# Four-layer tower on one core: the front of the next pass's graph attention made in the second and third layer, and three reorders

**Profiler page.** One profiled execution on the slowest core, in us unless ns is written; L12 is line 12 of the kernel. 1 busy time (PEld: TensorE's weight loads), 2 busy tenths in 40 slices (PEclk: granted clock), 3 DMA queues, 4 the chain that ended last, 5 costly groups with the idle time before them and its releaser, 6 DMA issues.

```text
span 1201.4 us, 21115 instructions
## 1 busy us (share of the span) xinstructions
PE 1094.5 (91%) x8153; PEld 789.1 (66%) x8153; DVE 768.7 (64%) x2886; ACT 519.9 (43%) x1394; POOL 153.8 (13%) x152
## 2 busy tenths in 40 slices
PE   5899999899899999899889999989989999989987
PEld 4767665677558766576656776666756866657664
DVE  6868677446666678454565777735565767944565
ACT  4824288222543259421442338721253327922144
POOL 1000340001001170000001044000100116000010
PEclk8999999999999999999999999999999999999999
DMA  8005000000001300000000500000000310000000
GB/s 217 2 1 111 1 2 2 1 1 1 1 6 43 68 1 2 1 2 1 1 1 6 110 1 1 1 1 1 1 1 5 71 41 1 1 1 1 1 1 5
DMA packets 6720, 21.49 MB, mean 18 GB/s; under 512 B 3474, under 2 KB 4307, under 8 KB 4828
## 3 DMA queue, kind: packets, MB, share of 16 engines
q1 hardware_dynamic: 6620, 20.15, 7.4%
HBM read 19.10 MB, written 1.05 MB: 17 GB/s over the span
## 4 chain that ended last, share of the span: by engine, by line
PE 61%; DVE 24%; ACT 6%; POOL 6%; issue 2%; DMA 1%; SPq 0%; POOLq 0%; DVEq 0%
PE ps L443 46%; PE ps L447 14%; POOL rstd L408 5%; DVE att L1980 2%; ACT pr L1167 1%; DVE parts L1478 1%; DVE qT L1980 1%; ACT pr L1141 1%; DMA vecs<-in_vecs 1%; DVE xc L1892 1%; DVE mv L1482 1%; ACT pT L1102 1%; DVE xn L1517 1%; DVE att L1778 1%; DVE pT L1829 1%
## 5 line engine op out<-in xcount | busy, mean ns | idle before, releaser
L443 PE MATMUL ps<-pack_early 128*128 128x128 f32 x1952 | 254.2, 281 | 0.2
L443 PEld LDWEIGHTS ps<-pack_early 128*128 128x128 f32 x1952 | 234.2, 194 | 15.1 <-issue 13.4
L408 POOL TENSOR_TENSOR rstd<-st,half 128x2 f32<-128x2 f32 x96 | 69.5, 738 | 943.8 <-DVE st L1485 826.1
L1141 ACT ACTIVATE pr<-ps,nb,exs 128x128 f32<-128x128 f32 (+1 forms) x256 | 127.2, 513 | 8.9 <-DVE nb L1585 8.9
L447 PE MATMUL ps<-pack_early,pr 128*128 128x128 f32 x536 | 81.0, 286 | 15.3 <-DVE pr L1595 7.4
L447 PEld LDWEIGHTS ps<-pack_early,pr 128*128 128x128 f32 x536 | 58.6, 143 | 43.4 <-DVE pr L1595 14.8
L1121 ACT ACTIVATE xT<-ps 64x256 f32<-64x256 f32 (+1 forms) x56 | 21.3, 380 | 143.8 <-PE ps L447 143.7
L1582 DVE TENSOR_REDUCE mx<-ps 128x2 f32<-128x256 f32 (+1 forms) x128 | 65.4, 553 | 25.1 <-PE ps L443 12.7
L443 PE MATMUL ps<-pack_late,xT 128*128 128x64 f32 (+4 forms) x288 | 62.8, 348 | 3.9 <-DVE sm L1786 3.7
L1595 DVE TENSOR_SCALAR pr<-pr,rr 128x128 f32<-128x128 f32 (+1 forms) x256 | 64.6, 316 | 2.3
L443 PE MATMUL ps<-kT,qT 64*128 64x128 f32 (+1 forms) x512 | 61.5, 360 | 0.0
(11 more groups left out here) (335 smaller groups left out, 1994.7 us busy)
## 6 DMA issues: line engine op xcount, KB each, us to landing
att<-prob_by_expert SPq DMA_DIRECT2D x16, 512.0 KB, 8.0
qT<-prob_by_expert SPq DMA_DIRECT2D x8, 512.0 KB, 13.3
pack_late<-in_late SPq DMA_DIRECT2D x1, 2752.0 KB
pack_early<-in_early SPq DMA_DIRECT2D x1, 704.5 KB, 8.1
w<-in_late SPq DMA_DIRECT2D x2, 340.0 KB
pack_early<-in_early SPq DMA_DIRECT2D x1, 544.0 KB
att<-in_ids SPq DMA_DIRECT2D x1, 512.0 KB
prob_by_expert<-prT SPq DMA_DIRECT2D x4, 128.0 KB, 2.2
```

The lines of the kernel that those rows point to most:

```text
L408: nc.gpsimd.tensor_tensor(rstd[c][:, 0:2], st[c][:, 2, 0:2], half[:, 0:1].to_broadcast([P, 2]), ALU.pow).then_inc(rstd_ready, 1)
L443: return nc.tensor.matmul(o, l, r, start=start, stop=stop, **k)
L1141: last = a(pr[c][:, 3 * P * e + at:3 * P * e + at + wd], bank(c, e)[:, at:at + wd], ACT.Exp, bias=nb[c][:, 2 * t + e:2 * t + e + 1], scale ...
```

**Old kernel.**

- measured time, median of 3: 1199.86 us (1199.22 to 1203.72)
- profiled execution, own time: 1203.26 us
- its span: 1201.4 us
- TensorE, busy: 1094.5 us (91%), of which products of the identity (line 443, f32, 128x128, 1952 of them) 254.2 us
- VectorE, ScalarE, GpSimd, busy: 768.7 us, 519.9 us, 153.8 us
- chain that ended last: TensorE 61%, VectorE 24%, ScalarE 6%, GpSimd 6%
- granted TensorE clock, mean: 0.983

**Reference program.**

```python
h = tok(ids)                                    # depends on the token id alone (64 ids): a table
h = h + L0_graph_attention(layernorm(h))        # 8 heads, mask from the edges
h = h + L0_lattice(layernorm(h))                # 64 experts, 6 a token, a 64x64 matrix each
h = h + L1_attention(layernorm(h))              # 16 heads, band of 128
h = h + L1_experts(layernorm(h))                # 32 experts, 1 a token
h = h + L2_attention(layernorm(h))              # 1 head, causal
h = h + L2_experts(layernorm(h))                # 8 experts, 1 a token, capacity counted over all sequences
h = h + L3_attention(layernorm(h))
h = h + L3_block(layernorm(h))                  # causal attention and 8 gated experts, 2 a token
# L0_graph_attention
scores = einsum('bnhd,bmhd->bhnm', q, k) * scale
w = softmax(where(mask, scores, -inf))
out = einsum('bhnm,bmhd->bnhd', w, v) @ Wo + bo
```

**Modification.** For passes after the first, the counts of the graph attention are made during the L1 experts (the code numbers the layers L0 to L3), the scores, maximum, subtraction and exponential of the first sequence around the L2 attention, and those of the second sequence in the L2 experts. What is left at the start of a pass is the product for the row counts, the table rows, and the multiplication. The one-hot rows are made in the L1 experts. The buffer `sm`, which now holds them from L2 to the end of the pass, is replaced there by `zb` and a part of `att`. Beside it: the powers for the L1 attention's scales are ordered by sequence, and its maxima stand ahead of the wait for them; the bias products of the lattice's output stand ahead of the copy that the other products wait for; in the L1 experts the hidden units of the second sequence stand behind the turns of the selection; in the L2 experts the divisions stand behind the product with the mask. Counts of `hold` are changed in several places (left out below for the most part).

```diff
@@ -429,8 +430,8 @@
...
                         add_turned(1, 0)
-                        for t in TILES:
-                            for c in CH:
+                        for c in CH:
+                            for t in TILES:
                                 q_scales(t, c, 0, 4)
@@ -650,8 +654,6 @@
...
                     if s == 0:
-                        if c == 0:
-                            hold(2, 2)
                         pe.wait_ge(q_sq, due(q_sq, 5 + c))
@@ -733,40 +735,55 @@
...
-            for i in range(PASSES):
-
-                for c in CH:
-                    pe.wait_ge(hotT_ready, due(hotT_ready, c + 1))
-                    pe.wait_ge(hot_ready, due(hot_ready, c + 1))
-                    if i == 0 and c == 1:
+            def graph_counts(ahead):
+
+                for c in CH:
+                    pe.wait_ge(hotT_ready, due(hotT_ready, c + 1, ahead))
+                    pe.wait_ge(hot_ready, due(hot_ready, c + 1, ahead))
+                    if ahead == 0 and c == 1:
                         pe.wait_ge(fold_copied, 1)
...
                     last.then_inc(a0_counts, 1)
-                    if c == 0 and i > 0:
-                        sequences_out()
-                    for t in TILES:
-                        mm(bank(c, t), hotT[c][:, t * P:(t + 1) * P], score_tab[:].rearrange("p a b -> p (a b)"),
-                           start=True, stop=False)
-                    if i > 0:
-                        pe.wait_ge(closed, due(closed, 0))
-                    for t in TILES:
-                        mm(bank(c, 2)[:, t * P:(t + 1) * P], hotT[c][0:D, t * P:(t + 1) * P],
-                           tabs[:].rearrange("p a b -> p (a b)"))
-                    pe.wait_ge(a0_pen, due(a0_pen, c + 1))
-                    for t in TILES:
-                        for j in TILES:
-                            mm(bank(c, 2)[:, T + t * D:T + (t + 1) * D], allow[:, j, t * P:(t + 1) * P], hot[c][:, j, :],
-                               start=(j == 0), stop=(j == 1))
-                    for t in TILES:
-
-                        last = mm(bank(c, t).rearrange("p (h v) -> p h v", h=8), penT[c][:, t * P:(t + 1) * P],
-                                  ident_b[0:D, 0:D].unsqueeze(1).to_broadcast([D, 8, D]), start=False, stop=True)
-                    last.then_inc(a0_scores, 1)
+
+            def graph_scores(ahead, c, banks):
+
+                for t in TILES:
+                    mm(banks[t], hotT[c][:, t * P:(t + 1) * P], score_tab[:].rearrange("p a b -> p (a b)"),
+                       start=True, stop=False)
+                if c == 0:
+                    pe.wait_ge(a0_pen, due(a0_pen, 2, ahead))
+                for t in TILES:
+
+                    last = mm(banks[t].rearrange("p (h v) -> p h v", h=8), penT[c][:, t * P:(t + 1) * P],
+                              ident_b[0:D, 0:D].unsqueeze(1).to_broadcast([D, 8, D]), start=False, stop=True)
+                last.then_inc(a0_scores, 1)
+
+            def graph_rows(c):
+
+                for t in TILES:
+                    for j in TILES:
+                        mm(bank(c, 3)[:, T + t * D:T + (t + 1) * D], allow[:, j, t * P:(t + 1) * P], hot[c][:, j, :],
+                           start=(j == 0), stop=(j == 1))
+                for t in TILES:
+                    last = mm(bank(c, 3)[:, t * P:(t + 1) * P], hotT[c][0:D, t * P:(t + 1) * P],
+                              tabs[:].rearrange("p a b -> p (a b)"))
+                last.then_inc(a0_rows, 1)
+
+            for i in range(PASSES):
+
                 if i == 0:
-                    mm(bank(1, 3)[0:D, 0:2 * D], fold_T[:, 1, :], w("L2_Wkv"))
-                    mm(bank(1, 3)[0:D, 6 * D:7 * D], fold_T[:, 0, :], w("L2_Wq")).then_inc(fold_ps, 1)
-                hold(3, 16)
+                    graph_counts(0)
+                    graph_scores(0, 0, (bank(0, 1), bank(1, 1)))
+                    graph_scores(0, 1, (bank(0, 0), bank(1, 0)))
+                graph_rows(0)
+                if i > 0:
+                    sequences_out()
+                graph_rows(1)
+                if i == 0:
+                    mm(bank(1, 2)[0:D, 0:2 * D], fold_T[:, 1, :], w("L2_Wkv"))
+                    mm(bank(1, 2)[0:D, 6 * D:7 * D], fold_T[:, 0, :], w("L2_Wq")).then_inc(fold_ps, 1)
+                hold(2 if i == 0 else 6, 16 if i == 0 else 3)
                 if i == 0:
@@ -845,16 +862,17 @@
...
                 lattice_spread(2).then_inc(lattice_all, 1)
-                hold(0, 2)
+                for c in CH:
+                    mm(tv(bank(c, 2)[:, 256:256 + 2 * D]), xT[c][D:D + 1, 0:P],
+                       w("L0_out")[D:D + 1, :].unsqueeze(1).to_broadcast([1, 2, D]), start=True, stop=False)
                 for c in CH:
...
                     for t in TILES:
-                        o = bank(c, 2)[:, 256 + t * D:256 + (t + 1) * D]
-                        mm(o, latT[c][:, t * P:(t + 1) * P], out_twice[:], start=True, stop=False)
-                        last = mm(o, xT[c][D:D + 1, t * P:(t + 1) * P], w("L0_out")[D:D + 1, :], start=False, stop=True)
+                        last = mm(bank(c, 2)[:, 256 + t * D:256 + (t + 1) * D], latT[c][:, t * P:(t + 1) * P], out_twice[:],
+                                  start=False, stop=(t == 1))
                     last.then_inc(proj_ready, 1)
-                features("L1_attn_in", xn, busy=20)
+                features("L1_attn_in", xn, busy=18)
                 n = TURN["L1_attn_in"]
@@ -896,18 +914,22 @@
...
-                features("L1_ffn_in", xn, rest=3, busy=10)
+                features("L1_ffn_in", xn, rest=3, busy=12)
                 project(TURN["L1_ffn_in"], xT, wide("L1_router"))
-                for c in CH:
+
+                def units(c):
                     for k4 in range(4):
...
                     last.then_inc(q_proj, 1)
+
+                units(0)
                 for c in CH:
...
                     last.then_inc(f1_turned, 1)
+                units(1)
                 for c in CH:
@@ -923,6 +945,8 @@
...
                     mm(bank(0, 2)[D * c:D * c + D, 0:T], w("L1_b2"), mT[c][:], start=True, stop=False)
+                if i + 1 < PASSES:
+                    graph_counts(1)
                 pe.wait_ge(f1_z, due(f1_z, 1))
@@ -935,7 +959,9 @@
...
-                features("L2_attn_in", xn, busy=11)
+                if i + 1 < PASSES:
+                    graph_scores(1, 0, (bank(0, 1), bank(1, 1)))
+                features("L2_attn_in", xn, busy=11 if i + 1 == PASSES else 0)
                 for c in CH:
@@ -951,9 +977,12 @@
...
                           lambda s, c, e: pT[c][0:D, T:2 * T], lambda s, c, e, kt_: vv[c][:, kt_, :],
-                          1, False, causal, D, busy=(3, 4))
-
-                features("L2_ffn_in", [xd[c][:].rearrange("p t a d -> p t (a d)") for c in CH], P, busy=11)
+                          1, False, causal, D, rest=(2, 6), busy=(3, 4))
+
+                if i + 1 < PASSES:
+                    pe.wait_ge(a0_max, due(a0_max, 1, 1))
+                    graph_scores(1, 1, (bank(0, 1), bank(1, 1)))
+                features("L2_ffn_in", [xd[c][:].rearrange("p t a d -> p t (a d)") for c in CH], P, busy=13 if i + 1 == PASSES else 2)
                 hold(0, 2)
@@ -972,6 +1001,8 @@
...
                 hold(0, 2)
+                if i + 1 < PASSES:
+                    pe.wait_ge(a0_max, due(a0_max, 2, 1))
                 for c in CH:
@@ -1177,13 +1208,17 @@
...
-            def due(s, n):
-                return i * A_PASS[name_of[s.num]] + n
+            def due(s, n, ahead=0):
+                return (i + ahead) * A_PASS[name_of[s.num]] + n
             for i in range(PASSES):
-                for c in CH:
-                    act.wait_ge(a0_max, due(a0_max, c + 1))
+                def graph_exp(c, ahead):
+                    act.wait_ge(a0_max, due(a0_max, c + 1, ahead))
                     a(sm[c][:], sm[c][:], ACT.Exp, scale=8 ** -0.5).then_inc(a0_exp, 1)
+
+                if i == 0:
+                    for c in CH:
+                        graph_exp(c, 0)
                 for c in CH:
@@ -1263,6 +1304,8 @@
...
                     a(mTb[c][0:8, :], bank(c, 3)[0:8, 0:T], ACT.Copy).then_inc(f2_mask, 1)
+                if i + 1 < PASSES:
+                    graph_exp(1, 1)
                 for c in CH:
@@ -1573,14 +1616,14 @@
...
-                        if s == 0:
-                            dve.wait_ge(scales_ready, due(scales_ready, 3 + c))
-                        if s == 2:
-                            dve.wait_ge(scales_ready, due(scales_ready, 6 + 2 * c))
                         dve.wait_ge(at_scores, due(at_scores, nth(s, c)))
...
                                                            AX.X, ALU.max))
+                        if s == 0:
+                            dve.wait_ge(scales_ready, due(scales_ready, 2 + 2 * c))
+                        if s == 2:
+                            dve.wait_ge(scales_ready, due(scales_ready, 6 + 2 * c))
```

(148 more changed lines are left out.)

**Effect.** New time over old: 0.9609, so faster.

The changed kernel takes 1152.36 us (median of 4, 1151.06 to 1157.6) against 1199.54 us (1198.38 to 1203.72): ratio 0.9609, 95% interval 0.9571 to 0.9647, about 47 us less. The profiled execution took 1151.06 us.

A forecast was written before the change was run, and what follows sets the result against it. The prediction took the chain of dependent steps as the bound, since much TensorE work is dummy products. Boundaries 26 plus reorders 17 minus moved work 1.5 gave about 42 us less: 1158 us, range 1148 to 1171 us.

The forecast's parts named there:

- the boundary of two passes: Start of a pass: with its front made earlier, the multiplication starts 8.6 us sooner at each of three boundaries, 26 us.
- The cost of the moved work: Moved pieces fall mostly into VectorE idle times or replace TensorE dummy products: charged 0.5 us a pass, 1.5 us in all.
- The scales: L1 attention: the maximum no longer waits 1.70 us for GpSimd powers, and one power fewer is waited for: 1.6 us.
- The lattice: Lattice output: its products behind the copy are halved, and the second sum comes 1.4 us earlier.
- The L1 experts: L1 experts: the product that follows 5.57 us of idle time starts 1.3 us earlier.
- The sum of the three reorders: L1 attention, lattice and L1 experts together: 4.3 us a pass, acting in all four passes, 17 us.

**Why the prediction was right where it was, and where it missed.**

**The time.** The forecast was 1158 us (1148 to 1171); measured were 1152.36 us, so 47 us less where about 42 were forecast. That the sum fits is in part luck: one term fell short and another came out at twice its size. The two profiles differ by 52.1 us. Of that the boundaries make 27.4 us, the L1 experts up to their sum 10.5 us (forecast 5.2), the scales of the L1 attention 6.6 us (forecast 6.4), the lattice up to the q rotation behind it 2.4 us (forecast 5.6), and a shorter start-up, which no term had, about 4 us; smaller differences make the rest.

**The main cause: the boundary of two passes.** The forecast was that the multiplication by the counts, the first large step of a pass, would come 8.6 us earlier, because scores, maxima, subtraction and exponential would already exist. The gap behind the last sum of the pass before fell from 9.55 to 0.40 us, 9.15 us at each of three boundaries, 27.4 us. Of it 0.3 us is paid just before the sum: the row-count products now stand ahead of the last transposes, and from the first gated product of a pass to its last sum it is 21.45 us in place of 21.15. That leaves 8.85 us against the forecast 8.6, which had 0.4 us taken off for the later sum. With the front moved and the reorders undone the kernel took 1168.1 us, 31.6 of the 47 us; with the reorders alone, the gap stayed at 9.56 us and the kernel took 1189.4 us.

**The cost of the moved work** was forecast at 0.5 us a pass and is nothing that shows: the stretch around the L2 attention that takes most of it up is 22.10 us long before and after. Both maxima and the first subtraction lie in VectorE's waits of 2.75 and 1.51 us, of which 0.23 and 0.32 us are left, and divisions made way for the second subtraction (from the cast to the product behind it 2.35 us before, 2.26 us after).

**The scales** of the L1 attention, whose first maxima now stand ahead of the wait for powers on GpSimd, were forecast at 1.6 us a pass. From the first sum of squares to the first scaled maximum it was 5.90 us and is 4.27 us, in all four passes: right.

**The lattice**, whose bias products now stand ahead of the copy, was forecast to bring its second sum, and what follows, 1.4 us earlier in each pass. This step failed in what it took to follow: the sum does come 1.8 us earlier (0.45 us behind the first sum in place of 1.45 us, and that one 0.8 us earlier), but in three of four passes no more than 0.1 to 0.2 us of the gain reaches the q rotation; in the fourth it is 1.8 us. The change had also cut dummy products there (20 to 18). Before, TensorE had nothing to do there for 1.18 us in two passes, with no fall behind it, and was never idle there in the other two, where the clock was at 0.50 on the dummy products themselves. With the change the dummy products ran at full clock and were done early, TensorE had nothing to do for 1.77 us, and in three passes the granted clock was at its lower level (1.2 GHz; means of 0.50 to 0.60 over 3 us) on the q projection. With 27 dummy products in that place the wait and the fall were gone in all four passes, and the kernel took 1147.8 us.

On this the Trainium skill, page "TensorE: Matmul & The Clock Gate", section "Part 1: The HAM clock gate", says that "the default state is throttled, and activity releases the throttle". The traces agree in part: three of four idle times of 1.77 us were followed by half clock, and there was none in the four passes once they were filled. But in the kernel before the clock was at 0.50 from 696 to 698 us although the trace shows TensorE busy without a gap from 690 to 702 us.

**The L1 experts**, where the hidden units of the second sequence now stand behind the turns of the selection, were forecast to start their product 1.3 us earlier in each pass; the term was mis-sized, it is 2.7 us in three passes and 1.0 us in the last. From the sum of the L1 attention to the product it was 12.24 us in three passes and 10.55 us in the last, and is 9.51 us in all. About 1.0 us is the reorder at full clock; the rest is half clock on the hidden units, which the change no longer has there. The prediction read VectorE's wait of 5.57 us ahead of the product as pure order and did not look at the clock of that stretch (0.50 from 502 to 504 us). The change had also raised the dummy products ahead of it from 10 to 12. Two more dummy products alone, in the kernel before, brought the product to 10.55 us but in part moved the half clock behind it, and the kernel's time didn't change measurably (0.9988, 0.9965 to 1.0011).

**The sum of the three reorders** was forecast at 17 us. On top of the front they give 1168.1 - 1152.4 = 15.7 us; alone, with the front left at the start of a pass, they gave 10.4 us. The forecast counted stage by stage without the clock. In the profile of the reorders alone half clock on the q projection took 1.6 us back in each of three passes, and the L1 attention was up to 4.8 us longer than before.

**What to carry to other kernels.**

Where passes follow each other strictly, look for work at the head of a pass that depends on the input alone, and lay it piece by piece into named idle times of the pass before; check in the trace that each of those waits still ends with the same engine as before. Dummy products that are to keep the clock up have to be counted again after every change around them: here two fewer, at full clock, left an idle time of 1.77 us. Read the granted clock of a stretch before pricing a reorder in it.

**What was not expected of the hardware.**

- A half-clock stretch can be moved without being removed: with 12 in place of 10 dummy products ahead of the L1 experts, in the kernel before, the clock was 1.00 from 501 to 503 us, and 0.50 from 505 to 507 us.
- The same idle time does not always cost clock: 1.77 us in each of four passes, half clock after three of them. And half clock can come with no idle time just ahead: with the front alone the mean clock was 0.51 to 0.56 over 2 us in each pass (125 to 127 us in the first) while the trace shows TensorE busy throughout, on dummy products.
- Runs of one kernel differ with the clock: the changed kernel took 1151.06 us at a mean of 0.990, 1151.95 and 1152.76 us at 0.988 and 1157.6 us at 0.987; the reorders alone gave 1183.52 to 1199.22 us in ten runs.
- The start-up ahead of the first pass, the same instructions in all kernels, ended (first penalty) at 65.97 us in the profile before, 60.27 us after, 59.40 with the front alone, 62.02 with the reorders alone, 63.26 in the kernel before with two more dummy products ahead of the L1 experts, and 58.96 us in the changed kernel with 27 dummy products ahead of the L1 attention. The three kernels without the moved front have the same start-up code and still differ by up to 3.95 us. Part of that is half clock (0.82 and 0.67 from 10 to 30 us before, 0.83 and 1.00 after); whether the rest has to do with the change stays open. At the first division of the first pass (82.16 us before, 77.91 us after) it is about 4 of the 52 us between the two profiles.
